# A five-stage graph network on one core: the order of split steps in the hybrid passes, and a deeper first edge layer beside the maximum pass

**Trace summary.** One profiled execution on the slowest core, in us unless ns is written; L12 is line 12 of the kernel. 1 busy time (PEld: TensorE's weight loads), 2 busy tenths in 40 slices (PEclk: granted clock), 3 DMA queues, 4 the chain that ended last, 5 costly groups with the idle time before them and its releaser, 6 DMA issues. The chain is left out here.

```text
span 14916.0 us, 414535 instructions
## 1 busy us (share of the span) xinstructions
PE 11149.1 (75%) x130325; PEld 10123.3 (68%) x130578; DVE 9703.4 (65%) x18669; ACT 7047.6 (47%) x13427; POOL 9164.0 (61%) x9383
## 2 busy tenths in 40 slices
PE   0377777669956588787868878887887888788585
PEld 0255555558945488787857767876876777778585
DVE  8666666656789823223257777777777777777624
ACT  0244444212226655555535555555555555555454
POOL 0366666667759576666736656665665666666474
PEclk9899999855556799999989999998999999999798
DMA  3233333322327665665635545553553554455463
GB/s 114 53 107 107 107 107 109 87 57 79 80 83 251 229 197 170 196 192 175 203 100 149 150 111 150 151 152 107 150 151 107 152 150 134 129 150 152 124 203 116
DMA packets 1358513, 2047.05 MB, mean 137 GB/s; under 512 B 548359, under 2 KB 769159, under 8 KB 1357063
## 3 DMA queue, kind: packets, MB, share of 16 engines
q1 hardware_dynamic: 1075681, 1689.32, 35.9%
q0 software_dynamic: 276480, 306.10, 10.6%
q10 hardware_dynamic: 5040, 35.13, 0.6%
HBM read 1600.25 MB, written 429.35 MB: 136 GB/s over the span
## 5 line engine op out<-in xcount | busy, mean ns | idle before, releaser
L1222 POOL DMA_INDIRECT rows_buf<-feature_table,idx_buf x3680 | 3731.6, 1014 | 1897.1 <-issue 1303.3
L897 POOL DMA_INDIRECT rows_buf<-feature_parts,idx_buf x2176 | 2055.5, 945 | 960.6 <-issue 392.3
L936 ACT ACTIVATE sums_space<-banks 128x384 bf16<-128x384 f32 x3920 | 1659.4, 449 | 1270.6 <-PE banks L953 1226.9
L751 POOL DMA_INDIRECT rows_buf<-attention_table,idx_buf x1664 | 1624.3, 976 | 819.3 <-issue 502.7
L953 PE MATMUL banks<-table_parts,tmp 128*128 128x192 bf16 x13720 | 1783.0, 247 | 385.1 <-DMA tmp<-one_hots 384.7
L966 PE MATMUL banks<-sums_space,tmp 128*128 128x192 bf16 x13720 | 1779.0, 247 | 0.0
L1274 ACT ACTIVATE sums_space<-onehot 128x448 bf16<-128x448 f32 (+1 forms) x1475 | 876.6, 594 | 1907.3 <-DVE onehot L1413 681.4
L1355 PE MATMUL banks<-sums_space,tmp 128*128 128x192 bf16 x14210 | 1380.1, 250 | 396.7 <-DVE sums_space L1447 333.3
L1355 PEld LDWEIGHTS banks<-sums_space,tmp 128*128 128x128 fp8e4 x14210 | 1248.5, 134 | 563.8 <-issue 558.1
L1342 PE MATMUL banks<-table_parts,tmp 128*128 128x64 bf16 x42630 | 1456.4, 195 | 138.5 <-issue 137.7
L1342 PEld LDWEIGHTS banks<-table_parts,tmp 128*128 128x128 fp8e4 x42630 | 1410.0, 99 | 151.1 <-issue 150.2
(11 more groups left out here) (406 smaller groups left out, 21690.7 us busy)
## 6 DMA issues: line engine op xcount, KB each, us to landing
tmp<-one_hots SPq DMA_DIRECT2D x1995, 448.0 KB
attr_buf<-cell_attr SPq DMA_DIRECT2D x1015, 128.0 KB
one_hots<-tmp SPq DMA_DIRECT2D x245, 448.0 KB
far_features<-tmp SPq DMA_DIRECT2D x368, 256.0 KB
rows_buf<-feature_table,idx_buf POOLq DMA_INDIRECT x3680
gathered_rows<-rows_buf SPq DMA_DIRECT2D x208, 272.0 KB
rows_buf<-gathered_rows SPq DMA_DIRECT2D x208, 272.0 KB
attr_buf<-far_features SPq DMA_DIRECT2D x184, 256.0 KB
```

Of the source, the lines that this page charges most:

```text
L751: pool.indirect_dma_start(out=slot_rows(u, t), out_offset=None, in_=source, in_offset=bass.IndirectOffsetOnAxis(ap=idx_buf[:, u, t:t + 1], ...
L897: pool.indirect_dma_start(out=far_rows[:, u, t, :], out_offset=None, in_=table3, in_offset=bass.IndirectOffsetOnAxis(ap=idx_buf[:, u, t:t ...
L936: act.activation(cell_rows[:, q, 0:width], bank[q][:, 0:width], ACT.Copy).then_inc(s_cells_sb, 1)
L1222: pool.indirect_dma_start(out=edge_rows[:, u, t, :], out_offset=None, in_=table, in_offset=bass.IndirectOffsetOnAxis(ap=idx_buf[:, u, t:t ...
```

**Starting point.**

| what | value |
|---|---|
| time, median of 3 runs | 14920.19 us (14919.62 to 14927.78) |
| profiled execution: time, span | 14917.74 us, 14916.0 us |
| busy share PE / PEld / DVE / ACT / POOL | 75 / 68 / 65 / 47 / 61 % |
| mean granted TensorE clock | 0.896 |
| maximum pass: first and last start of its reduction L1732 | 611.8 and 3046.0 us |
| hybrid passes: units (L1442) counted in 9400 to 11000 us | 379 |
| hybrid passes: units (L1442) counted in 11000 to 13000 us | 454 |
| 9400 to 10400 us: busy PE / DVE / ACT / POOL | 806.04 / 753.80 / 550.19 / 621.37 us |
| 1500 to 2300 us: busy PE / DVE / ACT / POOL | 599.56 / 551.75 / 324.50 / 527.22 us |

**Computes.**

```python
x = _layernorm(x + _L0_gnn_ref(...), axis=-1)   # attention: segment_max, exp, segment_sum
x = _layernorm(x + _L1_gnn_ref(...), axis=-1)   # three graph convolutions
x = _layernorm(x + _L2_gnn_ref(...), axis=-1)   # five layers with edge features
x = _layernorm(x + _L3_gnn_ref(...), axis=-1)   # mean aggregate, elu, norm over nodes

# attention, 4 heads, 12,500 nodes, 212,500 edges
e = jax.nn.leaky_relu(a_src[src] + a_dst[dst], NEG_SLOPE)
m = jax.ops.segment_max(e, dst, num_segments=n)

# L2: for each of 5 layers l
h = _leaky(x @ W1[l] + b1[l]) @ W2[l] + b2[l]
e = _leaky(edge_attr @ We1[l] + be1[l]) @ We2[l] + be2[l]
msg = h[src] * e * dot_scale[l]
agg = jax.ops.segment_sum(msg, dst, num_segments=n)
out = x + agg * res_w[l]
```

**Patch.** In the hybrid passes VectorE's turn is rewritten. It was: multiply of the next unit, one-hot, sums of a past unit, then for that same next unit the subtraction of the high part, a leaky, and the low part. Now it is: subtraction of the high part of the present unit, multiply of the next unit, low part of the present unit, one-hot, sums, leaky. ScalarE's, TensorE's and GpSimd's order in the hybrid passes is unchanged.

Beside the maximum pass, the first edge layer on TensorE and its copy on ScalarE run two evaluations ahead of the second edge layer instead of one; leaky moves to other places of VectorE's turn. The stores of the features are issued by ScalarE instead of SyncE. SyncE no longer waits for a group's rows to be spilled; GpSimd waits for it before it gathers into the slot again.

```diff
@@ hybrid pass, vector
-                def turn(w_past, w_next, w_later, w_ahead):
+                def turn(w_past, w_left, w_next, w_later, w_ahead):
+                    if w_left:
+                        rest_of_high(w_left)
                     if w_next:
                         multiply(w_next)
+                    if w_left:
+                        low_part(w_left)
                     if w_later and not w_later.near:
                         one_hot(w_later)
                     if w_past:
                         take_sums(w_past)
                         add_sums_of(w_past)
-                    if w_next:
-                        rest_of_high(w_next)
                     if w_ahead and w_ahead.near:
                         leaky(w_ahead)
-                    if w_next:
-                        low_part(w_next)
...
                     for pos in range(1, TURN + 1):
-                        turn(work(i, pos - 1), work(i, pos + 1), work(i, pos + 2), work(i, pos + 3))
+                        turn(work(i, pos - 1), work(i, pos), work(i, pos + 1), work(i, pos + 2), work(i, pos + 3))
@@ maximum pass, sync
-                def keep_features(f, n, m, side):
-                    sp.wait_ge(s_feat, m + 1)
-                    sp.sem_inc(s_turn, 1)
-                    to = of_group(last_features, first + f) if n == LAYERS - 1 else of_group(far_features, first + (f + n * NG))
-                    sp.dma_start(to, made[:, side, :]).then_inc(s_chunk[side], 16)
...
                     sp.dma_start(of_group(spill, g), rows_buf[:, u, :, :].rearrange("p t w -> p (t w)")).then_inc(s_spill[u], 16)
-                    sp.wait_ge(s_spill[u], (i + 1) * 16)
                     if ahead >= U:
                         sp.dma_start(idx_buf[:, u, :], of_group(src_idx, g + U)).then_inc(s_idx[u], 16)
-                    if m is None:
-                        return
-                    f = i * 2 + u // 2
-                    for n in ((0, 1), (2, 3, 4))[u % 2]:
-                        keep_features(f, n, m + n, side_of(u, n))
@@ maximum pass, gpsimd
-                       lambda e, g, i, u: e.wait_ge(s_split, g * 5 + 5))
+                       lambda e, g, i, u: (e.wait_ge(s_split, g * 5 + 5), e.wait_ge(s_spill[u], i * 16 + 16)))
@@ maximum pass, scalar
+                def keep_features(f, n, m, side):
+                    act.wait_ge(s_feat, m + 1)
+                    to = of_group(last_features, first + f) if n == LAYERS - 1 else of_group(far_features, first + (f + n * NG))
+                    act.dma_start(to, made[:, side, :]).then_inc(s_chunk[side], 16)
...
+                hidden_copy(1, 1, 1)
...
                     if u % 2 == 0:
                         taken(0)
                         begun(2)
-                        copied(1)
+                        kept(0)
+                        copied(2)
                         next_transposed()
                         taken(1)
                         begun(3)
-                        copied(2)
+                        kept(1)
+                        copied(3)
...
@@ maximum pass, vector
-                    if m is not None:
-                        n = (0, 2)[u % 2]
-                        leaky(m + n, side_of(u, n))
+                    if m is not None and u % 2 == 0:
+                        leaky(m, side_of(u, 0))
...
+                    if m is not None:
+                        leaky(m + (1, 3)[u % 2], side_of(u, (1, 3)[u % 2]))
                     for k in range(4):
                         pair_maximum(g + 1, k)
-                        if m is not None and (u % 2, k) in ((0, 2), (1, 0), (1, 2)):
-                            n = {(0, 2): 1, (1, 0): 3, (1, 2): 4}[u % 2, k]
-                            leaky(m + n, side_of(u, n))
+                        if m is not None and (u % 2, k) in ((0, 3), (1, 2)):
+                            leaky(m + (2, 4)[u % 2], side_of(u, (2, 4)[u % 2]))
@@ maximum pass, tensor
+                hidden_layer(1, 1, 0, None)
...
-                        made_here = (((0, "edge"), (1, "hidden"), (1, "edge"), (2, "hidden")),
-                                     ((2, "edge"), (3, "hidden"), (3, "edge"), (4, "hidden"), (4, "edge"), (5, "hidden")))[u % 2]
+                        made_here = (((0, "edge"), (2, "hidden"), (1, "edge"), (3, "hidden")),
+                                     ((2, "edge"), (4, "hidden"), (3, "edge"), (5, "hidden"), (4, "edge"), (6, "hidden")))[u % 2]
```

More of the change, by code:

```diff
@@ L1486, in turn @@
                         add_sums_of(w_past)
-                    if w_next:
-                        rest_of_high(w_next)
                     if w_ahead and w_ahead.near:
                         leaky(w_ahead)
-                    if w_next:
-                        low_part(w_next)
-                turn(None, None, None, work(0, 0))
-                turn(None, None, work(0, 0), work(0, 1))
-                turn(None, work(0, 0), work(0, 1), work(0, 2))
+                turn(None, None, None, None, work(0, 0))
+                turn(None, None, None, work(0, 0), work(0, 1))
+                turn(None, None, work(0, 0), work(0, 1), work(0, 2))
                 dve.sem_inc(s_acc, EARLY_ADDS)
-                turn(None, work(0, 1), work(0, 2), work(0, 3))
+                turn(None, work(0, 0), work(0, 1), work(0, 2), work(0, 3))
                 with dve.Fori(0, TURNS) as i:
                     for pos in range(1, TURN + 1):
-                        turn(work(i, pos - 1), work(i, pos + 1), work(i, pos + 2), work(i, pos + 3))
+                        turn(work(i, pos - 1), work(i, pos), work(i, pos + 1), work(i, pos + 2), work(i, pos + 3))
                 for pos in range(1, TAIL + 1):
-                    turn(work(TURNS, pos - 1, True), work(TURNS, pos + 1, True), work(TURNS, pos + 2, True),
-                         work(TURNS, pos + 3, True))
+                    turn(work(TURNS, pos - 1, True), work(TURNS, pos, True), work(TURNS, pos + 1, True),
+                         work(TURNS, pos + 2, True), work(TURNS, pos + 3, True))
                 dve.wait_ge(s_acc, ALL_ADDS)
@@ L1542, in _ @@
             def _(sp):
-                for side in range(2):
-                    sp.sem_inc(s_chunk[side], 16)
+                for u in range(U):
+                    sp.sem_inc(s_spill[u], 16)
                 first = sp.value_load(feature_i[0:1, 0:1], min_val=0, max_val=NG - MADE_PAIRS)
@@ L1594, in _ @@
                     body((ITER - 1) * U + u, ITER - 1, u, U - 1 - u, None)
-                for side in range(2):
-                    sp.wait_ge(s_chunk[side], 16 * (MADE_PAIRS * LAYERS // 2) + 16)
+                for u in range(U):
+                    sp.wait_ge(s_spill[u], 16 * ITER + 16)
             @block.gpsimd
@@ L1609, in _ @@
                 act.sem_inc(s_edge, 2)
+                for side in range(2):
+                    act.sem_inc(s_chunk[side], 16)
+                first = act.value_load(feature_i[0:1, 0:1], min_val=0, max_val=NG - MADE_PAIRS)
+                act.sem_inc(s_slice, 1)
+                def keep_features(f, n, m, side):
+                    act.wait_ge(s_feat, m + 1)
+                    to = of_group(last_features, first + f) if n == LAYERS - 1 else of_group(far_features, first + (f + n * NG))
+                    act.dma_start(to, made[:, side, :]).then_inc(s_chunk[side], 16)
                 def hidden_copy(m, n, side):
@@ L1638, in _, with kept @@
                     transposed(g, g)
+                hidden_copy(1, 1, 1)
                 def body(g, i, u, ahead, m):
+                    def kept(n):
+                        keep_features(i * 2 + u // 2, n, m + n, side_of(u, n))
                     def taken(n):
@@ L1668, in body @@
                         begun(4)
-                        copied(3)
+                        kept(2)
+                        copied(4)
                         next_transposed()
@@ L1672, in body @@
                         begun(5)
-                        copied(4)
+                        kept(3)
+                        copied(5)
                         taken(4)
                         begun(6)
-                        copied(5)
+                        kept(4)
+                        copied(6)
                 each_max_group(act, body)
+                for side in range(2):
+                    act.wait_ge(s_chunk[side], 16 * (MADE_PAIRS * LAYERS // 2) + 16)
             @block.vector
@@ L1693, in _ @@
                 dve.wait_ge(s_dve, d.count)
-                dve.wait_ge(s_slice, 1)
+                dve.wait_ge(s_slice, 2)
                 d.add(dve.tensor_copy(feature_i[:, :], feature_from[:, :]))
@@ L1846, in piece @@
                         slot = u // 2
-                        if n == "h":
-                            return
                         at, kind = n
@@ L1854, in piece @@
                         else:
-                            hidden_layer(m + at, 0, 1 - slot, i + (1 + slot))
```

(5 more changed lines are left out.)

**Estimate beforehand.** The prediction took the VectorE-ScalarE relay to bound the hybrid passes and GpSimd's gathers to remain in the maximum pass. Its terms summed as 14920 + 740 - 270 = 15390 us, range 15000 to 15720.

**Outcome.** Slower: a run takes 2.9% more time than it did.

| | before | after |
|---|---|---|
| time, median | 14920.04 us (14912.03 to 14927.78, 8 runs) | 15348.81 us (15343.09 to 15353.03, 8 runs) |
| ratio to before | 1 | 1.0287, 95% interval 1.0276 to 1.0298 |
| span of the profiled execution | 14916.0 us | 15333.8 us |
| mean granted TensorE clock | 0.896 | 0.885 |
| maximum pass, first to last start of its reduction | 611.8 to 3046.0 = 2434.2 us | 613.0 to 2723.0 = 2110.0 us |

By the medians the kernel became 429 us slower; the two profiled executions lie 418 us apart. Their spans split these 418 us: the maximum pass won 324 us, the five hybrid passes with the stages between them lost 742 us.

A forecast was written before the change was run, and what follows sets the result against it.

The forecast's parts named there:

- The cause of the loss: Hybrid passes: a near unit's multiply must wait for subtraction, middle part and row copy in sequence, some 1.2 us with handovers.
- Its size: Hybrid passes: 16 of 40 units lose 1.2 us; with smaller terms 0.5 us a unit over 1475, about +740 us.
- Leaky: Hybrid passes: the way from a multiply through high part, bias and hidden copy to leaky stays as long as before.
- The maximum pass: TensorE's 288.0 us wait for leaky and GpSimd's 184.4 us for indices go; at most -310 us, perhaps -270.
- engines that meet in PSUM: Maximum pass: engines still meeting in PSUM leave perhaps -270 us of the at most -310 us gain.
- the floor: Maximum pass: GpSimd's gathers stay, 10.2 us a group against 11.9, over 184 groups at most -310 us.
- The way to the other side: Hybrid passes: row copy does not hold the multiply, some 500 us saved, about 14150 us; chance of faster by over 0.2%: 0.10.

**Why the prediction was right.**

**The cause of the loss.** Forecast: the new order of VectorE makes the multiply of a near unit wait for ScalarE's copy of its source rows (the row copy), which still stands behind the middle part, which needs VectorE's subtraction of the high part. Shown. With only ScalarE's two copies swapped, the changed kernel went from 15348.81 to 14203.87 us, and VectorE's wait for the row copy from 1158.9 us to none. That chain, and not the interleaving on VectorE itself, made the kernel slower. The Trainium skill, Perfetto Trace Analysis, section Tensor Engine Instruction, says of the execution queues that "ACT/DVE/GPSIMD are strict FIFO"; these traces agree: in the changed kernel no row copy started before the middle part written ahead of it. Its data was mostly there by then: with the two copies swapped, where it stands one copy earlier, only 54 of 1015 row copies waited for TensorE's rows.

**Its size.** Forecast: +740 us for the hybrid passes. Their span grew by 742.0 us, and with their part of the change alone the kernel took 15653.02 against 14909.06 us, +744. VectorE's waits for ScalarE over the whole run:

| VectorE waits before | before | after | after, copies swapped |
|---|---|---|---|
| subtraction of the high part, L1442 | 524.6 us | none | 1.4 us |
| low part, L1447 | 299.1 us | 3.2 us | 54.3 us |
| multiply of a near unit, L1413 | none | 1158.9 us | none |
| leaky, L1398 | 133.9 us | 524.2 us | 510.0 us |
| sum | 957.6 us | 1686.3 us | 565.7 us |

The sums differ by +728.7 and -391.9 us, the spans of the hybrid passes by +742.0 and -385.9 us. The wait itself came in 986 of 1015 near units, 1158.9 / 986 = 1.18 us each, and was set off in part by the 820 us of waits that the interleaving did save.

The forecast was of the net: 1.2 us lost where a near unit is followed by a near one and a leaky stands between the multiplies, 16 of 40 units, and next to nothing elsewhere. The distances from the start of one multiply to the next, before and after, bear this out in place and size. The 550 distances that lead to a near unit which is itself followed by a near one grew by 1.30 us each, 717 us together. The 455 that lead to a near unit followed by a far one, with no leaky between, grew by 0.15 us each, though the multiply waited there too; the 455 that lead to a far unit shrank by 0.09 us each. The forecast had 0.4 x 1475 = 590 places at 1.2 us, 708 us: a few places too many and a little too few microseconds for each, so that +740 meets +742 to 2 us is partly luck, but the loss comes where it was said to come.

**Leaky.** Forecast: the way from a multiply through high part, bias and hidden copy to leaky stays as long. It did: from the start of a multiply to the start of the next leaky the median was 2.57 us before and 2.58 us after. What changed is where VectorE waits. Leaky now stands ahead of the subtraction of the high part and is the first to meet this chain of ScalarE, so the wait before the subtraction (524.6 us) went and the wait before leaky grew by 390.3 us.

**The maximum pass.** Forecast: the waits for leaky and for indices go, GpSimd's gathers remain, at most -310 us and -270 in practice. Mechanism right: in 1000 to 2300 us TensorE's wait for leaky fell from 288.0 to 6.8 us, GpSimd's for indices from 184.4 to 4.3 us, and gathers with the gaps behind them fill the time. The term was under-sized: the span of the pass shrank by 324.2 us, and with this part of the change alone the kernel was 300 us faster. Two steps made it too small. 40 us had been held back for engines that meet in PSUM; TensorE does wait there now (132.6 us of 1300 for the reduction), but behind GpSimd's pace, so no cost of it shows. And the gathers took 965 ns where the floor had been computed with 980: 15 ns x 8 x 184 = 22 us, enough for the other 14 us. The two reasons for the gain, the deeper first layer and SyncE freed of the stores, were changed together and not tested apart.

**The sum.** 14920 + 740 - 270 = 15390 us was forecast, 15348.81 us measured, 41 us less. The maximum pass alone accounts for 54 us less; the hybrid passes took 2 us more, and the other 11 us are the difference between the medians (429 us) and the profiled executions (418 us). The way to the other side, that the row copy does not hold the multiply, gave some 14150 us; the kernel with ScalarE's copies swapped, in which it doesn't hold it, took 14203.87 us. There two errors partly cancel: the hybrid passes saved 385.9 / 1475 = 0.26 us a unit and not 0.35, and the maximum pass saved more than 270 us.

**What to carry to other kernels.**

When work on one engine is interleaved, write down for each of its instructions which instruction of the partner engine it needs, and what stands ahead of that one in the partner's program. A shift by one step on one side only turns a harmless order on the other side into a serial chain: here a copy that nobody waited for became 1159 us of waiting, and moving it ahead of its neighbour turned 3% slower into 5% faster. Judge such a reorder by the whole turn, not by the wait it removes, and try both engines' orders together: the same swap on ScalarE without VectorE's new order made the kernel 1% slower (15060.65 against 14909.06 us).

**What the runs showed of the hardware.**

- Each gather of GpSimd in the maximum pass had a gap of the same length: 308.2 us of "issue" for 1025 gathers, 0.30 us each, beside 965 ns of work; in the kernel before, 261.8 us for 872 gathers, 0.30 us each, too. Where gathers are back to back, 8 of them take 8 x (0.965 + 0.301) = 10.1 us, and that set the pace of the maximum pass (10.16 us a group).
- The near multiply on the same operands and shape took 617 ns in the median where few of them had waited, and 625 ns (624 with the hybrid passes changed alone) where almost every one had waited for ScalarE; with the copies swapped it was 617 ns again. The cause was not tested.
